# Separate instruction orders for even and odd half steps, and the query's sine product moved from GpSimd to VectorE

## What was changed

Each engine gets two orders, `half_even` and `half_odd`, in place of `half`. On TensorE, turning the queries moves behind the last weighing of an even half step, and behind score 3 in an odd one; scores, probability turns and projections stand elsewhere than before. The sine product leaves POOL; DVE does it, reading the query in PSUM, just ahead of the cosine product. `sine_q` signals DVE alone. The DVE's key rotation is cut in two (`turn_k_parts`, `sum_k`), ScalarE's `take_kv` in three and its `take_q` in two; the first score of a half step and the second probability turn now wait for `q_taken` by themselves. The pieces of the weights are dealt out anew. In the diff, new functions stand whole and the removed `half` of each engine is the one printed above.

```diff
@@ all engines: chunks of weights by (phase, parity) @@
 SPLITS = {
-    (-2, 0): ((), (), ((W_KV, 0),), ((W_KV, 1),)),
-    (-2, 1): (((W_KV, 2),), ((W_KV, 3),), ((W_Q[0], 0), (W_Q[0], 1)), ((W_Q[0], 2), (W_Q[0], 3))),
-    (-1, 0): ((), ((W_Q[1], 0),), ((W_Q[1], 1),), ((W_Q[1], 2), (W_Q[1], 3))),
-    (0, 0): tuple(((W_O[0], c),) for c in range(KD)),
-    (0, 1): ((), ((W_O[1], 0),), ((W_O[1], 1),), ((W_O[1], 2), (W_O[1], 3))),
+    (-2, 0): ((), (), ((W_KV, 0),), ((W_KV, 1), (W_KV, 2))),
+    (-2, 1): (((W_KV, 3),), ((W_Q[0], 0),), ((W_Q[0], 1), (W_Q[0], 2)), ((W_Q[0], 3),)),
+    (-1, 0): tuple(((W_Q[1], c),) for c in range(KD)),
+    (0, 0): (((W_O[0], 0), (W_O[0], 1)), ((W_O[0], 2),), ((W_O[0], 3),), ()),
+    (0, 1): (((W_O[1], 0), (W_O[1], 1)), ((W_O[1], 2),), ((W_O[1], 3),), ()),
 }
@@ GpSimd @@
-    def sine_q(m, par, s):
...
-        pool.tensor_tensor(part_s[:], q_raw[:], turn[par][:, 1:2, :].to_broadcast([P, REP, DH]), ALU.mult
-                           ).then_inc(q_sine, 1)
...
-    def half(j, s, v, k, phase, blk):
...
+    def half_even(j, v, k, x, phase, blk):
+        if k:
+            rstd_k(k[0])
+        next_weights(phase, 1, 0, blk)
+        if k:
+            low_k(*k)
+        if v:
+            scale_probs(j, 1, 0)
+            low_v(*v)
+        if k:
+            rstd_q(k[0], k[2])
+        next_weights(phase, 1, 1, blk)
+        next_weights(phase, 1, 2, blk)
+        if v:
+            scale_probs(j, 1, 1)
+        if x:
+            load_tokens(*x)
+        if v:
+            scale_probs(j, 1, 2)
+            scale_probs(j, 1, 3)
+    def half_odd(j, v, k, phase, blk):
+        if v:
+            low_v(*v)
+        next_weights(phase, 0, 0, blk)
+        if k:
+            low_k(*k)
+        if v:
+            scale_probs(j, 0, 0)
+        if k:
+            rstd_q(k[0], k[2])
+        next_weights(phase, 0, 1, blk)
+        next_weights(phase, 0, 2, blk)
+        if v:
+            scale_probs(j, 0, 1)
+            scale_probs(j, 0, 2)
+            scale_probs(j, 0, 3)
@@ TensorE @@
     def turn_q(m, s):
-        pe.wait_ge(q_raw_ready, 2 * m + s + 1)
         pe.wait_ge(q_roped, 2 * m + s + 1)
         if not m_is_first(m):
             pe.wait_ge(pt_low, KT * (2 * m + s - 2) + 4)
         elif s == 1:
             pe.wait_ge(q_low, 1)
+            pe.wait_ge(q_taken, 1)
         for h in range(REP):
             mm = pe.transpose(ps[:, PT[1], h * T:(h + 1) * T], q_rot[:, h], ident[:])
         mm.then_inc(q_turned, 1)
...
         pe.matmul(to, q_h[s][:, h], k_h[s][:].rearrange("p j t -> p (j t)"), start=True, stop=False)
         pe.matmul(to, q_h[s][:, h], k_l[s][:].rearrange("p j t -> p (j t)"), start=False, stop=False)
         pe.matmul(to, q_l[s][:, h], k_h[s][:].rearrange("p j t -> p (j t)"), start=False, stop=True)
-        if h == 0 and s == 0:
-            pe.wait_ge(k_taken, m + 1)
+        if h == 0:
+            pe.wait_ge(q_taken, j + 1)
+            if s == 0:
+                pe.wait_ge(k_taken, m + 1)
         pe.matmul(s_ps[:, slot, CACHED:KEYS], q_t[s][:, h], k_new[par][:, s], start=True, stop=True
                   ).then_inc(scored, 1)
     def turn_probs(i, s, t):
         if t == 1:
-            pe.wait_ge(q_low, min(i + 2, GROUPS) if isinstance(i, int) else i + 2)
+            queries = min(i + 2, GROUPS) if isinstance(i, int) else i + 2
+            pe.wait_ge(q_low, queries)
+            pe.wait_ge(q_taken, queries)
         else:
...
-    def half(i, n, par, s, scores, queries, out_rows, keys=None):
...
+    def half_even(i, n, par, scores, queries, out_rows):
+        if scores:
+            score(*scores, 0)
+            score(*scores, 1)
+        turn_probs(i, 0, 0)
+        if out_rows:
+            project_out(*out_rows)
+        weigh(i, n, par, 0, 0)
+        turn_probs(i, 0, 1)
+        if queries:
+            project_q(*queries, 0, 2)
+        turn_probs(i, 0, 2)
+        if queries:
+            project_q(*queries, 2, KD)
+        weigh(i, n, par, 0, 1)
+        turn_probs(i, 0, 3)
+        turn_probs(i, 0, 4)
+        weigh(i, n, par, 0, 2)
+        if scores:
+            score(*scores, 2)
+        weigh(i, n, par, 0, 3)
+        weigh(i, n, par, 0, 4)
+        if queries:
+            turn_q(queries[0], 0)
+            turn_k(queries[0])
+        if scores:
+            score(*scores, 3)
+    def half_odd(i, n, par, scores, queries, out_rows, keys):
+        if out_rows:
+            project_out(*out_rows)
+        if scores:
+            score(*scores, 0)
+            score(*scores, 1)
+        if queries:
+            project_q(*queries, 0, 2)
+        turn_probs(i, 1, 0)
+        turn_probs(i, 1, 1)
+        if queries:
+            project_q(*queries, 2, KD)
+        weigh(i, n, par, 1, 0)
+        turn_probs(i, 1, 2)
+        turn_probs(i, 1, 3)
+        weigh(i, n, par, 1, 1)
+        if scores:
+            score(*scores, 2)
+        weigh(i, n, par, 1, 2)
+        turn_probs(i, 1, 4)
+        if scores:
+            score(*scores, 3)
+        if queries:
+            turn_q(queries[0], 1)
+        if keys:
+            project_kv(*keys)
+        weigh(i, n, par, 1, 3)
+        weigh(i, n, par, 1, 4)
@@ ScalarE: take_kv becomes take_v, take_raw_k and square_k; copy_q holds the second copy of take_q @@
-    def half(i, s, v, k, phase, blk, keys=None):
...
+    def half_even(i, v, k, phase, blk):
+        high_probs(i, 0, 0)
+        if v:
+            exp_scores(i + 1, 1, 0)
+            exp_scores(i + 1, 1, 1)
+        for u, c in splits(phase, 0)[0]:
+            split_piece(u, c, blk)
+        high_probs(i, 0, 1)
+        if v:
+            high_v(*v)
+        high_probs(i, 0, 2)
+        for u, c in splits(phase, 0)[1]:
+            split_piece(u, c, blk)
+        if k:
+            high_k(*k)
+            take_raw_q(k[0], 0)
+        for u, c in splits(phase, 0)[2]:
+            split_piece(u, c, blk)
+        high_probs(i, 0, 3)
+        high_probs(i, 0, 4)
+        if k:
+            square_q(k[0], 0)
+        high_o(i)
+        if k:
+            take_k(k[0], k[1])
+            take_q(k[0], 0)
+            copy_q(k[0], 0)
+        for u, c in splits(phase, 0)[3]:
+            split_piece(u, c, blk)
+        if v:
+            exp_scores(i + 1, 1, 2)
+            exp_scores(i + 1, 1, 3)
+    def half_odd(i, v, k, phase, blk, keys):
+        if v:
+            high_v(*v)
+        for u, c in splits(phase, 1)[0]:
+            split_piece(u, c, blk)
+        if v:
+            exp_scores(i + 1, 0, 0)
+        if k:
+            high_k(*k)
+        high_probs(i, 1, 0)
+        for u, c in splits(phase, 1)[1]:
+            split_piece(u, c, blk)
+        high_probs(i, 1, 1)
+        if k:
+            take_raw_q(k[0], 1)
+        if v:
+            exp_scores(i + 1, 0, 1)
+        high_probs(i, 1, 2)
+        high_probs(i, 1, 3)
+        if k:
+            square_q(k[0], 1)
+        high_probs(i, 1, 4)
+        for u, c in splits(phase, 1)[2]:
+            split_piece(u, c, blk)
+        if k:
+            take_q(k[0], 1)
+            copy_q(k[0], 1)
+        if v:
+            exp_scores(i + 1, 0, 2)
+            exp_scores(i + 1, 0, 3)
+        if keys:
+            take_v(*keys)
+            take_raw_k(*keys)
+        high_o(i)
+        for u, c in splits(phase, 1)[3]:
+            split_piece(u, c, blk)
+        if keys:
+            square_k(keys[0])
@@ VectorE @@
+    def turn_k_parts(m, par):
         dve.wait_ge(k_raw_ready, m + 1)
         dve.wait_ge(rstd_ready, 3 * m + 1)
         wait(dve, k_roped, m)
-        wait(dve, k_turned, m)
         dve.wait_ge(turn_loaded[par], 16 * (m // 2 + 1))
         for h in range(HB):
             for part, f in ((part_ck, 2), (part_sk, 3)):
...
+    def sum_k(m):
+        wait(dve, k_turned, m)
         dve.wait_ge(k_read, m + 1)
         dve.tensor_tensor(k_rot[:, :, 0:64], part_ck[:, :, 0:64], part_sk[:, :, 64:128], ALU.add)
...
+    def sine_q(m, par, s):
         dve.wait_ge(q_raw_ready, 2 * m + s + 1)
         wait(dve, q_roped, 2 * m + s)
         if s == 0:
             dve.wait_ge(turn_loaded[par], 16 * (m // 2 + 1))
+        dve.tensor_tensor(part_s[:], q_ps, turn[par][:, 1:2, :].to_broadcast([P, REP, DH]), ALU.mult
+                          ).then_inc(q_sine, 1)
+    def cosine_q(m, par, s):
+        dve.wait_ge(q_sine, 2 * m + s + 1)
         dve.tensor_tensor(q_ps, q_ps, turn[par][:, 0:1, :].to_broadcast([P, REP, DH]), ALU.mult
                           ).then_inc(q_cosine, 1)
     def sum_q(m, s):
         wait(dve, q_turned, 2 * m + s)
         dve.wait_ge(q_cosine, 2 * m + s + 1)
-        dve.wait_ge(q_sine, 2 * m + s + 1)
...
-    def half(i, s, scores, queries, out_rows, phase, blk, keys=None):
...
+    def half_even(i, scores, queries, out_rows, phase, blk):
+        if scores:
+            mask_scores(*scores, 0)
+            mask_scores(*scores, 1)
+        low_probs(i, 0, 0)
+        if scores:
+            invert_sum(i + 1, 1, 0)
+        if out_rows:
```

(214 more changed lines are left out.)

17 lines of the change are left out of this document (removed).

## The program it belongs to

```python
q = einsum('bsd,ed->bse', x, Wq)    # 32 query heads of 128
k, v = einsum(x, Wk), einsum(x, Wv)   # 8 key heads
q, k = rope(rmsnorm(q, q_norm_w), pos), rope(rmsnorm(k, k_norm_w), pos)
# rope(t) = concat(t1*cos - t2*sin, t2*cos + t1*sin), t1 and t2 the halves of a head
k_all = concat(k_cache[block_table], k)   # 512 cached keys and 128 new ones
scores = where(valid, einsum('bqhd,bkhd->bhqk', q, k_all) / sqrt(128), -1e30)
o = einsum('bhqk,bkhd->bqhd', softmax(scores), v_all)
return x + einsum('bse,de->bsd', o, Wo)
```

## The kernel as it stood

| what | before |
|---|---|
| median of three runs | 1559.12 us (1555.98 to 1559.24) |
| the profiled execution: its own time, its span | 1556.83 us, 1555.1 us |
| busy: PE, DVE, ACT, POOL | 1448.4, 1035.2, 848.1, 615.2 us |
| PE busy in 500 to 700, 900 to 1100, 1300 to 1500 us | 191.54, 188.48, 193.47 us of 200 |
| granted TensorE clock, mean of the span | 0.986 of full speed |
| chain that ended last, by engine | PE 69%, issue 8%, DVE 8%, POOL 7%, ACT 5% |

### Its profile

How to read it: one execution, slowest core, us unless ns; L and a number is a source line. 1 busy time by engine, 2 the same in 40 slices (tenths; PEclk the granted TensorE clock), 3 DMA queues, 4 the chain that set the end, 5 groups by cost and what they waited for, 6 DMA issues and landing times.

```text
span 1555.1 us, 31398 instructions
## 1 busy us (share of the span) xinstructions
PE 1448.4 (93%) x7328; PEld 1164.5 (75%) x7328; DVE 1035.2 (67%) x2072; ACT 848.1 (55%) x2167; POOL 615.2 (40%) x794
## 2 busy tenths in 40 slices
PE   6999998995799999999999989999999999999997
PEld 4467776994688888777788877778887777788885
DVE  4367786664576666777666667676666777666664
ACT  1111122343666666667666657676665767666663
POOL 1000000001455545554555455455455555555451
PEclk9999998997999999999999999999999999999999
DMA  9211112444122222322221132322222332122101
GB/s 221 67 47 38 40 41 77 154 149 138 49 49 52 52 66 76 105 79 75 53 52 51 51 106 75 104 50 53 64 54 77 102 83 71 52 52 52 51 10 54
DMA packets 128339, 112.43 MB, mean 72 GB/s; under 512 B 86946, under 2 KB 108451, under 8 KB 125523
## 3 DMA queue, kind: packets, MB, share of 16 engines
q1 hardware_dynamic: 115490, 73.03, 17.7%
q0 software_dynamic: 7408, 31.63, 6.4%
q10 hardware_dynamic: 5312, 6.29, 1.1%
HBM read 102.49 MB, written 8.39 MB: 71 GB/s over the span
## 4 chain that ended last, share of the span: by engine, by line
PE 69%; issue 8%; DVE 8%; POOL 7%; ACT 5%; DVEq 1%; DMA 1%; ACTq 1%; POOLq 0%
PE ps L686 12%; PE ps L688 12%; PE ps L687 11%; POOL part_s L544 5%; PE ps L883 5%; PE ps L738 4%; DVE pt_l L1577 3%; PE ps L901 3%; PE ps L701 2%; PE ps L898 2%; PE ps L899 2%; PE ps L868 2%; PE ps L866 2%; PE ps L871 2%; PE ps L867 2%
## 5 line engine op out<-in xcount | busy, mean ns | idle before, releaser
L550 POOL TENSOR_SCALAR prob<-prob,rden 128x640 f32<-128x640 f32 x256 | 205.7, 803 | 250.9 <-DVE rden L1571 250.9
L1175 ACT ACTIVATE prob<-ps,negmax 128x640 f32<-128x640 f32 x256 | 204.6, 799 | 181.4 <-DVE negmax L1566 181.0
L1577 DVE TENSOR_TENSOR pt_l<-ps,pt_h 128x512 fp32r<-128x512 f32 x320 | 215.3, 685 | 56.8 <-ACT pt_h L1181 56.7
L1566 DVE CUSTOM_DVE_ANT_0 ps<-ps,mask,rs_q 128x640 f32<-128x640 f32 x256 | 222.3, 887 | 12.7 <-issue 6.4
L1181 ACT CAST pt_h<-ps 128x512 fp32r<-128x512 f32 x320 | 175.4, 582 | 66.5 <-PE ps L883 66.5
L883 PE MATMUL ps<-ident,prob 128*128 128x128 f32 x1280 | 182.6, 273 | 5.8 <-POOL prob L550 5.8
L544 POOL TENSOR_TENSOR part_s<-q_raw,turn 128x512 f32<-128x512 f32 x64 | 83.3, 1302 | 261.6 <-ACT q_raw L1154 261.6
L883 PEld LDWEIGHTS ps<-ident,prob 128*128 128x128 f32 x1280 | 155.8, 140 | 39.7 <-POOL prob L550 6.5
L686 PE MATMUL ps<-w_h,x_hl 128*128 128x512 f32 x384 | 164.4, 428 | 6.3 <-DVE w_l L1467 3.5
L688 PE MATMUL ps<-w_h,x_hl 128*128 128x512 f32 x384 | 152.8, 398 | 0.0
L687 PE MATMUL ps<-w_l,x_hl 128*128 128x512 f32 x384 | 152.1, 396 | 0.0
(11 more groups left out here) (223 smaller groups left out, 3299.0 us busy)
## 6 DMA issues: line engine op xcount, KB each, us to landing
kc<-in_k_cache SPq DMA_DIRECT2D x512, 32.0 KB, 1.8
vc<-in_v_cache SPq DMA_DIRECT2D x512, 32.0 KB, 1.7
x_hl<-x_scratch POOLq DMA_DIRECT2D x30, 512.0 KB, 4.0
w_raw<-in_w SPq DMA_DIRECT2D x8, 1024.0 KB, 4.9
turn<-turn_scratch SPq DMA_DIRECT2D x32, 256.0 KB, 3.4
w_raw<-in_wq POOLq DMA_DIRECT2D x6, 1024.0 KB, 5.7
w_raw<-in_wo POOLq DMA_DIRECT2D x6, 1024.0 KB, 5.6
w_gu<-in_w_gu SPq DMA_DIRECT2D x11, 512.0 KB, 3.4
```

The lines of the kernel that those rows point to most:

```text
L550: pool.tensor_scalar(prob[s][:, h], prob[s][:, h], rden[:, s, h:h + 1], 1.0, ALU.mult, ALU.mult).then_inc(prob_ready, 1)
L1175: act_e.activation(prob[s][:, h], s_ps[:, h % 2, 0:KEYS], ACT.Exp, bias=negmax[:, s, h:h + 1], scale=-1.0, accum_out=den[:, s, h:h + 1]).t ...
L1566: dve.tensor_tensor_reduce(x, x, mask[par][:], rs_q[:, s, h:h + 1], 3.4e38, ALU.add, ALU.min, negmax[:, s, h:h + 1]).then_inc(masked, 1)
L1577: dve.tensor_tensor(pt_l[x][:], ps[:, PT[t % 2]], pt_h[x][:].bitcast(F32), ALU.subtract).then_inc(pt_low, 1)
```

## Forecast, written ahead of the run

TensorE was taken to bound the attention. Of 38 us waited at the turns of the queries, about 10 us were taken back for new waits, leaving 28 us: 1559 to 1531 us, range 1514 to 1553.

## On the chip

The kernel now needs 3.3% less time.

| what | before | after |
|---|---|---|
| median of four runs each | 1557.55 us | 1505.09 us (1503.23 to 1507.23) |
| ratio, 95% interval | | 0.9666 (0.9641 to 0.9691) |
| profiled execution: span | 1555.1 us | 1501.5 us |
| granted TensorE clock, mean | 0.986 | 0.987 |
| busy: PE, DVE, ACT, POOL | 1448.4, 1035.2, 848.1, 615.2 us | 1432.9, 1053.6, 845.3, 532.4 us |

The kernel is 52 us faster; 1531 us with a range down to 1514 us was forecast. The first line is the busy time on the page of after, the second its chain that ended last. The chain is now 84% TensorE, where it was 69%, and POOL is all but gone from it.

A forecast was written before the change was run, and what follows sets the result against it.

The forecast's parts named there:

- TensorE bounds the attention, and the turns of the queries are its main wait.: Attention, 500 to 1500 us: TensorE busy about 954 of 1000 us; 56 turns of the queries wait 32.8 us in total.
- 38 us can go, 0.59 us at each of 64 turns.: TensorE's turns of the queries: waits of 0.59 us in each of 64 half steps, 38 us, can go.
- What TensorE does not fill comes almost wholly from the turns, and about 10 us come back as new, shorter waits.: TensorE in the attention: turns wait 32.8 us, the next wait costs 4.3 us; new, shorter waits take back about 10 us.
- the sum: Whole kernel: 38 us saved at the turns less about 10 us of new waits leaves 28 us, 1559 to 1531 us.
- The change attacks twice, first by the sine on DVE, 0.70 us in place of 1.30 us and a hop.: Query rotation: sine product on DVE should take 0.70 us, in place of 1.30 us on POOL and a hop between engines.
- TensorE turns the queries later, behind 4.5 to 5 us of other matmuls.: After the query projection: some 4.5 to 5 us of other matmuls, against an estimated 4 to 4.5 us on ACT and DVE.
- The way to the other side, low parts and the output's split held up on DVE by 0.7 us in every half step.: DVE's queue: 0.7 us delay per half step gives 7 us more, 1566 us; slower by over 0.2% had chance 0.12.

## Afterwards

### Why the time fell further than predicted

The main cause of the 52 us is the place of the query's turn in TensorE's order. Time lost means here the distance between the starts of two matmuls, less the distance where nothing waits. Before, TensorE lost 53.1 us of the attention at the 64 turns of the queries, because the rotated query and the low part behind it were not ready; after, 8.3 us. Moving the turn one weighing (0.69 us) later in the old orders, with the two moves on DVE and ACT that this needs and the sine product left on POOL, gave 27 us alone. Moving it one place earlier in the changed kernel took 36 us back: the turns lost 24.7 us more and the projections 17.7. Two other parts were needed for the whole. With the old dealing of the weight pieces the changed kernel took 1517.5 us, and with the sine product left on POOL, in even half steps ahead of the low part of the keys, 1553.6 us, since the cache loads then came late.

Point by point:

- *TensorE bounds the attention, and the turns of the queries are its main wait.* Right: the matmuls, at undisturbed distances, make the same 1070 us of it before and after, and the time that the turns lost fell by 45 us.
- *38 us can go, 0.59 us at each of 64 turns.* This term was too small. The 0.59 us is the idle time of the profile, and this counts from the recorded end of the matmul before. A pair of matmuls has a record of 0.38 us, but where nothing waited the next turn started 0.22 us behind the pair's start, so each such wait was some 0.16 us longer than shown. By the starts of matmuls a turn in a half step away from the changes of weight blocks lost 0.7 to 0.8 us, and all of them 53.1 us.
- *What TensorE does not fill comes almost wholly from the turns, and about 10 us come back as new, shorter waits.* This step failed most: the turns made 53.1 of 98.3 us lost, and the sum put what would change in the rest at nothing. Projections, scores and the turns of keys and probabilities lost 16.6 us less (42.1 before, 25.5 after), 14.6 of it in the 18 half steps around the three changes of weight blocks. The sum treated all half steps alike, though TensorE's busy time before was 188.5 us of 200 in a stretch with such a change and 193.5 us in one largely without, and it gave the new dealing of weight pieces nothing. With the old dealing put back the changed kernel took 12 us more, and those half steps lost the 15 us again. The 10 us themselves came near by luck: weighing lost 8.8 us more, but around the changes of blocks and at the two ends of the attention. The reasons given for it, sums behind two low parts and close output projections, would have shown in the 36 half steps away from these, where weighing lost nothing and the turns 2.4 us. Together: 53.1 − 8.3 = 45 us at the turns, 16.6 us elsewhere, less 8.8 us at the weighing, is about 52 us.
- *The change attacks twice, first by the sine on DVE, 0.70 us in place of 1.30 us and a hop.* This step failed as a mechanism. On POOL the product had run beside the cosine product on DVE; on DVE the two run one behind the other. Moved alone, it gave 7 to 8 us. And with the product left on POOL, behind the low parts of values and keys, the new orders took 1506.4 us, as good as the change's 1505.1. The Trainium skill's "GPSIMD Engine Reference", section "Engine selection", prefers VectorE for element by element work with two inputs, as about twice as fast; the traces agree (1.29 us against 0.69 us for 512 columns), but the faster instruction was not what the time hung on.
- *TensorE turns the queries later, behind 4.5 to 5 us of other matmuls.* Right: 4.9 us in an even half step, where the sums ended 0.1 us before the turn; before, it was 3.4 us.
- *The way to the other side, low parts and the output's split held up on DVE by 0.7 us in every half step.* It did not come. DVE did the 64 sine products, 44 us, as forecast; its busy share rose from 67% to 70%, and the time lost at weighing and projections together rose by 3 us (19.0 to 22.1).

Where the product stands on POOL does matter under the new orders: ahead of the low part of the keys the kernel took 1553.6 us, behind it 1535.6, behind the low parts of values and keys 1506.4. With the same product of 1.29 us in all three, the first key load of a step started 3.3 us behind the turn of the queries in an even half step, 2.1 us behind it and 4.0 us ahead of it (medians). ACT waited 51.6, 35.1 and no us for key loads, and 6.6 in the changed kernel (all in 950 us). Not tried: the new dealing of pieces in the old orders, the moves on DVE and ACT without the later turn, and the values first with the product on DVE.

### What to carry to other kernels

When the bounding engine waits at one place in every round, look first at how much independent work stands between producer and consumer in its own order; moving the consumer back by one group of matmuls can give more than a faster producer. Before an operation is moved to a faster engine, see whether it ran beside the operation behind which it will now stand. Read what a wait costs from the distance between starts of matmuls, against the same distance where nothing waits, and look at stretches that differ (here the changes of weights) by themselves.

### What the runs showed of the hardware

- A matmul's record is longer than the time that it holds the engine: records of 0.39 us stood 0.23 us apart in all these traces. TensorE's busy time fell by 15.5 us with the same 7328 matmuls at nearly the same granted clock (0.986 and 0.987), so recorded busy time is not work alone.
- SyncE's page loads in the changed kernel, a key and a value DMA each, were issued 1.74 us apart, so that 16 pages filled 27 us of a step of 33.6 us. An engine that computes nothing set when ACT could go on: with the sine product on POOL, freeing the value buffer earlier, and with it the start of these loads, gave 29 us (1535.6 to 1506.4 us).
